# Attention with two heads in the two halves of the partitions, and the two row-maximum matmuls of a step side by side

**Profiler page.** The page is one execution under the profiler, slowest core; times in us unless marked ns, Lnnn a source line. Parts: engine busy times, 40 slices in busy tenths (PEclk is TensorE's granted clock), DMA queues, the critical chain, the costliest instruction groups (busy, mean ns, idle before and its releaser), DMA issues. The chain is left out here.

```text
span 2163.2 us, 27098 instructions
## 1 busy us (share of the span) xinstructions
PE 1948.3 (90%) x8488; PEld 1299.6 (60%) x8488; DVE 1271.5 (59%) x2111; ACT 855.8 (40%) x1247; POOL 384.6 (18%) x408
## 2 busy tenths in 40 slices
PE   3999996999999599998699999789999985999998
PEld 1777774555555377776477777544444432777776
DVE  6555556556553555655655555467676655655555
ACT  3433342445445344333343343215464563433433
POOL 5000004323230500000600000222232306100000
PEclk8999997899999799999699999869999997999999
DMA  4000003111110300000300000121121204000000
GB/s 150 1 1 1 0 0 92 48 42 48 37 50 3 110 1 1 0 0 26 107 1 1 1 0 0 41 57 44 35 50 34 49 3 133 1 10 11 0 10 10
DMA packets 37484, 65.34 MB, mean 30 GB/s; under 512 B 14240, under 2 KB 15152, under 8 KB 37296
## 3 DMA queue, kind: packets, MB, share of 16 engines
q1 hardware_dynamic: 29200, 54.83, 8.9%
q0 software_dynamic: 8192, 9.47, 1.7%
HBM read 33.04 MB, written 2.10 MB: 16 GB/s over the span
## 5 line engine op out<-in xcount | busy, mean ns | idle before, releaser
L76 PE MATMUL pair_b<-x_hi,f_w_hi 128*128 128x512 f32 x992 | 412.8, 416 | 0.0
L614 DVE TENSOR_TENSOR f_hidden<-f_hidden,pair_b 128x512 f32<-128x512 f32 x248 | 170.2, 686 | 392.2 <-PE pair_b L78 347.4
L458 ACT ACTIVATE f_hidden<-pair_b 128x512 f32<-128x512 f32 x248 | 148.3, 598 | 623.3 <-PE pair_b L78 622.9
L77 PE MATMUL pair_b<-x_lo,f_w_hi 128*128 128x512 f32 x992 | 394.0, 397 | 0.0
L78 PE MATMUL pair_b<-x_hi,f_w_lo 128*128 128x512 f32 x992 | 392.7, 396 | 0.0
L1231 DVE TENSOR_REDUCE a_neg_max<-pair_a 128x1 f32<-128x512 f32 (+3 forms) x512 | 293.8, 586 | 76.4 <-PE pair_a L892 51.1
L1108 ACT ACTIVATE a_probs<-pair_b 128x1024 f32<-128x1024 f32 (+3 forms) x256 | 218.3, 859 | 188.5 <-PE pair_b L907 100.7
L889 PE MATMUL pair_a<-a_k_stack,a_q_stack 96*128 96x512 f32 (+3 forms) x512 | 228.5, 456 | 34.9 <-DVE a_neg_max L1231 15.5
L76 PEld LDWEIGHTS pair_b<-x_hi,f_w_hi 128*128 128x128 f32 x992 | 190.5, 192 | 55.9 <-issue 14.2
L76 PE MATMUL pair_a<-f_hid_hi,f_w_hi 128*128 128x512 f32 x496 | 212.4, 428 | 11.9 <-ACT f_hid_hi L430 6.6
L77 PEld LDWEIGHTS pair_b<-x_lo,f_w_hi 128*128 128x128 f32 x992 | 190.5, 192 | 46.1 <-issue 7.7
(11 more groups left out here) (140 smaller groups left out, 2547.3 us busy)
## 6 DMA issues: line engine op xcount, KB each, us to landing
f_raw<-in_ffn SPq DMA_DIRECT2D x62, 384.0 KB, 3.8
a_q_stack<-a_qk_hi SPq DMA_DIRECT2D x256, 36.0 KB
a_k_stack<-a_qk_hi SPq DMA_DIRECT2D x128, 36.0 KB
a_k_stack<-a_qk_lo POOLq DMA_DIRECT2D x128, 36.0 KB, 2.0
a_k_stack<-a_qk_hi POOLq DMA_DIRECT2D x128, 36.0 KB, 2.0
a_q_stack<-a_qk_lo SPq DMA_DIRECT2D x128, 36.0 KB
x<-in_x SPq DMA_DIRECT2D x4, 512.0 KB, 6.2
a_probs<-in_wqk SPq DMA_DIRECT2D x4, 512.0 KB, 4.5
```

The source lines that it names most:

```text
L76: pe.matmul(out, w_hi, x_hi, start=start, stop=False)
L77: pe.matmul(out, w_hi, x_lo, start=False, stop=False)
L458: act.activation(act_g[k % 2], psg[k % 2], ACT.Silu).then_inc(act_made, 1)
L614: dve.tensor_tensor(act_g[k % 2], act_g[k % 2], psu[k % 2], ALU.mult).then_inc(up_used, 1)
```

**Starting point.**

| | us |
|---|---|
| measured, median of 3 | 2159.81 |
| span of the profiled execution | 2163.2 |
| TensorE matmul records | 1948.3 (90%) |
| VectorE busy | 1271.5 (59%) |
| ScalarE busy | 855.8 (40%) |
| GpSimd busy | 384.6 (18%) |
| L889, row-maximum matmuls, x512 | 228.5 |
| L904, score matmuls, x512 | 173.8 |
| L1231, VectorE row maxima, x512 | 293.8 |
| L1108, ScalarE exponentials, x256 | 218.3 |

**Reference program.**

```python
q, k, v = (proj(Wq, bq), proj(Wk, bk), proj(Wv, bv))       # (b, 16, 512, 16)
scores = jnp.einsum('bhqd,bhkd->bhqk', q, k) / jnp.sqrt(jnp.float32(HD))
scores = scores + slopes[:, None, None] * distances        # first attention only
scores = jnp.where(causal, scores, jnp.finfo(scores.dtype).min)   # first attention only
attn = jax.nn.softmax(scores, axis=-1)
ctx = jnp.einsum('bhqk,bhkd->bhqd', attn, v)
return ctx @ Wo + bo
```

**Modification.** The three stacked products of a head now stand without gaps, 54 rows, and two heads share a tile: heads 0 and 1 of a group at partitions 0 to 53, heads 2 and 3 at partitions 64 to 117. Score matmuls contract over 54 rows, those of half 0 or of half 1. A pair in `scores` is now one head of each half, with both mask matmuls behind both score matmuls. The two units of row maxima of a step are again one head of each half, and both stand ahead of `scores`. The stacks aren't cleared any more at the start, and the copies of the row maxima into the stack are four a group in place of three, as they leave out the middle product and go by halves.

```diff
@@ -50,7 +50,8 @@
 HG = H // G
 ROW_M, ROW_A, ROW_D = 0, 1, 2
 ROWS = ROW_D + HD
-STACK = 96
+HALF = 64
+STACK = 3 * ROWS
 RANK = 16
 NEG = -1e30
 SLOTS = G * TT * HG // 2
@@ -65,7 +66,7 @@
 QK_SLOTS = (4, 12, 20, 27)
 
 SYNC_STACKED, POOL_STACKED = 16 * 4 * HG, 16 * 2 * HG
-MAX_STACKED = 16 * 3
+MAX_STACKED = 16 * 4
 
 
 ROUTER_STEPS = ((0, 2, 4, 11), (0, 3, 8, 15))
@@ -692,7 +693,7 @@
         qk = [sb(f"{n}_all", [P, S], F32) for n in "qk"]
         qk_hi = sb("qk_hi", [P, 2, 2, S], F32R)
         qk_lo = sb("qk_lo", [P, 2, 2, S], F32R)
-        stack = [sb(f"{n}_stack", [STACK, G, HG, S], F32R) for n in "qk"]
+        stack = [sb(f"{n}_stack", [P, G, 2, S], F32R) for n in "qk"]
         neg_max = sb("neg_max", [P, 2, TT, HG], F32)
         max_hi = sb("max_hi", [HG, S], F32R)
         max_lo = sb("max_lo", [HG, S], F32R)
@@ -719,7 +720,6 @@
         loaded = sem("loaded")
         w_hi_made = sem("w_hi_made")
         w_split = sem("w_split")
-        set_up = sem("set_up")
         bias_made = sem("bias_made")
         ln = sh.norm
         a_full = sem("a_full")
@@ -768,13 +768,20 @@
                     return 2 * g + t - at
             return None
 
-        def stack_group(eng, which, rows, g, done):
-
-            for row in rows:
-                src = {0: qk_hi, 32: (qk_hi, qk_lo)[which], 64: (qk_lo, qk_hi)[which]}[row]
+        def rows_of(half, term=0, count=STACK):
+
+            return slice(HALF * half + ROWS * term, HALF * half + ROWS * term + count)
+
+        def stack_group(eng, which, terms, g, done):
+            for term in terms:
+                src = (qk_hi, (qk_hi, qk_lo)[which], (qk_lo, qk_hi)[which])[term]
                 for j in range(HG):
-                    eng.dma_start(stack[which][row:row + ROWS, g, j].bitcast(F32),
+                    eng.dma_start(stack[which][rows_of(j // 2, term, ROWS), g, j % 2].bitcast(F32),
                                   src[32 * j:32 * j + ROWS, which, g % 2].bitcast(F32)).then_inc(done, 16)
+
+        def head_of(n):
+
+            return n // 2 % 2 + 2 * (n % 2)
 
         with nc.Block() as block:
             @block.sync
@@ -791,20 +798,19 @@
                     for dst, src in ((slope, "slope"), (ramp, "ramp"), (mask_in, "masks")):
                         sp.dma_start(dst[:], dram[src]).then_inc(loaded, 16)
 
-                sp.wait_ge(set_up, 2)
-
                 def stack_qk(g, groups):
 
                     sp.wait_ge(parts_ready, groups)
                     stack_group(sp, 1, (0,), g, sync_stacked[g % 2])
-                    stack_group(sp, 0, (0, 32, 64), g, sync_stacked[g % 2])
+                    stack_group(sp, 0, (0, 1, 2), g, sync_stacked[g % 2])
 
                 def stack_max(m, g):
 
                     sp.wait_ge(max_lo_made, m + 1)
-                    for row, src in ((0, max_hi), (32, max_hi), (64, max_lo)):
-                        sp.dma_start(stack[0][row:row + 1, g].bitcast(F32), src[:].bitcast(F32)
-                                     ).then_inc(max_stacked, 16)
+                    for term, src in ((0, max_hi), (2, max_lo)):
+                        for half in range(2):
+                            sp.dma_start(stack[0][rows_of(half, term, 1), g].bitcast(F32),
+                                         src[2 * half:2 * half + 2].bitcast(F32)).then_inc(max_stacked, 16)
 
                 def chunk(b, last):
                     for g in range(G):
@@ -824,9 +830,6 @@
 
             @block.gpsimd
             def _(pool):
-                for which in range(2):
-                    pool.memset(stack[which][:].bitcast(F32), 0.0).then_inc(set_up, 1)
-
                 def split_lo(b, n):
                     which = n % 2
                     pool.wait_ge(qk_hi_made, 2 * G * b + n + 3)
@@ -838,10 +841,8 @@
 
                     pool.wait_ge(qk_lo_made, made)
                     pool.sem_inc(parts_ready, 1)
-                    stack_group(pool, 1, (32, 64), g, pool_stacked[g % 2])
-
-
-                pool.wait_ge(set_up, 2)
+                    stack_group(pool, 1, (1, 2), g, pool_stacked[g % 2])
+
 
                 for g in range(G):
                     stack_k(g, 2 * g + 4)
@@ -882,12 +883,13 @@
 
                 def max_scores(unit, g, n, parity):
 
-                    q, j = n // HG, n % HG
+                    q, j = n // HG, head_of(n)
                     use_a(unit)
                     out = ps_a[parity]
                     end = k_end(q)
-                    ins = pe.matmul(out[:, 0:end], stack[0][:, g, j, q * P:(q + 1) * P], stack[1][:, g, j, 0:end],
-                                    start=True, stop=not causal)
+                    rows = rows_of(j // 2)
+                    ins = pe.matmul(out[:, 0:end], stack[0][rows, g, j % 2, q * P:(q + 1) * P],
+                                    stack[1][rows, g, j % 2, 0:end], start=True, stop=not causal)
                     if causal:
                         ins = pe.matmul(out[:, q * P:end], mask[:, 0], mask[:, 1], start=False, stop=True)
                     ins.then_inc(a_full, 1)
@@ -899,12 +901,13 @@
                     pe.wait_ge(b_taken, B_UNITS * m + u + 1)
                     lo = q_start(k)
                     for half in range(2):
-                        j = 2 * pair + half
-                        out = ps_b[u % 2][:, half]
-                        ins = pe.matmul(out[:, lo:S], stack[1][:, g, j, k * P:(k + 1) * P],
-                                        stack[0][:, g, j, lo:S], start=True, stop=not causal)
-                        if causal:
-                            ins = pe.matmul(out[:, lo:lo + P], mask[:, 0], mask[:, 2], start=False, stop=True)
+                        rows = rows_of(half)
+                        ins = pe.matmul(ps_b[u % 2][:, half, lo:S], stack[1][rows, g, pair, k * P:(k + 1) * P],
+                                        stack[0][rows, g, pair, lo:S], start=True, stop=not causal)
+                    if causal:
+                        for half in range(2):
+                            ins = pe.matmul(ps_b[u % 2][:, half, lo:lo + P], mask[:, 0], mask[:, 2], start=False,
+                                            stop=True)
                     ins.then_inc(b_full, 1)
 
                 def attend(m, g, k):
@@ -916,7 +919,7 @@
                     lo = q_start(k)
                     for j in range(HG):
                         ins = pe.matmul(ps_o[32 * j:32 * (j + 1), lo:S], v_one[:, k, HG * g + j],
-                                        probs[:, (2 * k + j // 2) % PROBS, j % 2, lo:S], start=(k == 0),
+                                        probs[:, (2 * k + j % 2) % PROBS, j // 2, lo:S], start=(k == 0),
                                         stop=(k == TT - 1), tile_position=(0, 32 * j), skip_group_check=True)
                     ins.then_inc(pv_made, 1)
 
@@ -1014,16 +1017,13 @@
                                 p, here, each = g % 2, g // 2 + 1, G // 2
                                 pe.wait_ge(sync_stacked[p], each * SYNC_STACKED * b + here * SYNC_STACKED)
                                 pe.wait_ge(pool_stacked[p], each * POOL_STACKED * b + here * POOL_STACKED)
-                            unit, parity = next_a()
-                            max_scores(unit, g % G, 2 * u, parity)
+                            for n in (2 * u, 2 * u + 1):
+                                unit, parity = next_a()
+                                max_scores(unit, g % G, n, parity)
                         if t % 8 == 0:
 
                             pe.wait_ge(max_stacked, MAX_STACKED * (m + t // 8 + 1))
                         scores(m + t // 8, t // 8, t % 8)
-                        if t < end:
-                            unit, parity = next_a()
-                            max_scores(unit, g % G, 2 * u + 1, parity)
-
                         k = (t - 3) // 2
                         if t % 2 == 1 and k >= 0:
                             attend(m + k // TT, k // TT, k % TT)
```

**Outcome.** The edit cost 7.6% of the run time.

The kernel after takes 2327.78 us, median of 4 runs (2310.12 to 2332.42), against 2160.71 us for the kernel before, run beside it. The ratio is 1.0762, with a 95% interval of 1.0719 to 1.0804: 167 us slower, outside the range that was given and on the other side.

What follows compares the result with a forecast made beforehand. No single engine sets the pace; TensorE's stream comes first in the causal stretch, and TensorE and VectorE take turns without a mask. 2160 - 17 + 19 + 6 - 18 = 2150 us, range 2105 to 2190.

Steps and rivals of the forecast that it cites:

- The row maxima gain little there, for a mask matmul over all 128 rows still stands between them: Causal attention, row-maximum matmuls: little gain from overlap expected, no term of their own in the sum.
- A pair of scores with its masks falls from 0.7 to 0.45 us, 17 us kept: Causal attention, score pairs: overlap saves 0.2 us on average over 128 steps, 26 us, two thirds kept.
- The strongest way to the other side: the changes between half and full rows drain the array, about 2185 us: Rival: row halves don't overlap or height changes drain the array, leaving only new waits; 0.37 chance of slower overall.
- The order costs 25 us: Second row maximum ahead of scores: about 19 us behind projections (64 steps), 6 us ahead of attends without a mask.
- 18 us come back where there is no mask: Attention without a mask: a score pair shrinks from 0.61 to 0.4 us, returning perhaps 18 us on TensorE's own stretches.
- The dropped memsets don't lie on the path: Clearing of the stacks at the start: dropping it was given no term in the sum.

**Why the prediction was wrong.**

The main cause of the 167 us is the height of the score matmuls (row maxima included) in the causal attention: 54 rows, between mask matmuls of 128 rows. Each change between the two heights costs time on TensorE. Two comparisons show it. With the three products stacked to 54 rows and nothing else changed, one head a tile and the old order, the kernel took 2404.1 us, and with 12 rows of zeros added, 66 rows, 2201.6 us; from one 128-column score matmul with its mask to the next it was 0.42 us at 54 rows and 0.18 us at 66, both at 2.4 GHz. And when the masks of the changed kernel were cut to 54 rows of the same half, it fell from 2327.8 to 2222.0 us, and its causal attention from 466.3 to 355.8 us. The Trainium skill, in "TensorEngine Tiling (Array Packing)", under Key Properties, says: "Mode switching requires drain: Changing tiling mode (not just tile) drains the TensorE". The trace agrees, with 0.42 against 0.18 us; that the two heights are two modes is read from the price, which is there at 54 rows and gone at 66. The second cause is the new order, 48 us when it was made alone.

Point by point:

- **"The row maxima gain little there, for a mask matmul over all 128 rows still stands between them": the step that failed most.** The mask between them was seen, and the row maxima were put at nothing. They lost: at 2.4 GHz a row maximum of 384 columns with its mask went from 0.32 to 0.54 us. The causal attention has 256 of them, which makes about 58 us at the full clock (an estimate from 0.22 to 0.23 us each).
- **"A pair of scores with its masks falls from 0.7 to 0.45 us, 17 us kept": wrong.** The two matmuls did overlap, but the holes around the masks ate the gain. At 2.4 GHz a pair of 512 columns with both masks went from 0.73 to 0.65 us, and one of 128 columns from 0.38 to 0.47 us; over the four widths nothing is left. At 1.2 GHz a pair of 384 columns did gain, 1.12 to 0.95 us. With masks of equal height two row maxima of 512 columns, masks included, took 0.38 us. The Trainium skill's page "TensorE: Matmul & The Clock Gate", under "Measured speedup vs the span model", prices a pack at one matmul plus about 4 ns for each further tile; the last figure comes near that, as one matmul of this width with its mask took 0.35 to 0.37 us.
- **"The strongest way to the other side: the changes between half and full rows drain the array, about 2185 us": the mechanism was named, its price was not.** It was taken as the loss of a gain, and not as a new cost. A step of the causal attention has six such changes, and there are 128 steps. The old order with the packing alone took 2274.8 us, 114 us over the kernel before and 102 of them in the causal attention.
- **The granted clock was left out.** The sum worked at the old pace, and in the causal attention the clock fell from 0.93 to 0.70. Of the 136 us added there, 20 came with the order alone and about 58 are the row maxima at full clock; the rest, 55 to 60 us, is then what the lower clock costs (an estimate, as part of the time is spent waiting for VectorE). Holes and a low clock went together in part only: with 54 rows, one head a tile and a hole at every mask it was 0.68, with the packing and the old order 0.75, without height changes at the masks 0.83. But with four height changes a step in place of six it was 0.84, no lower than without them. What sets it isn't shown.
- **"The order costs 25 us": right in kind, half in size.** The old 96-row stacks with both row maxima ahead of the scores took 2208.6 us, 48 us more than before. In the attention without a mask alone it was 28 us, where TensorE's wait ahead of the row maxima grew from 21.0 to 38.4 us. The wait behind a projection was foreseen; what the sum left out is that VectorE too finds its next unit later (23.8 to 35.1 us idle), as the step keeps only two banks for the row maxima.
- **"18 us come back where there is no mask": wrong as a net gain.** There the packing with the old order took 421.1 against 404.1 us, 17 us more, of which some 8 us may be variation between executions. The overlap is real, but two things worked against it: the clock was 0.86 in place of 0.93, and TensorE waited longer for VectorE ahead of the row maxima (32.7 against 21.0 us). Why the clock is lower there isn't settled: at 66 rows, unpacked and with no overlap, it was 0.86 as well. With the new order the packing cost nothing more in this attention: 430.8 to 439.1 us in three kernels with it, 432.2 us with the order alone.
- **"The dropped memsets don't lie on the path": wrong by about 5 us.** The first mask matmul of the causal attention starts at 361.5 us, where it was 367.2 us with the memsets; from the end of the FFN to it, the four kernels with memsets took 40.4 to 41.9 us and the four without 35.9 to 36.4. VectorE's cast of the mask, at 336.6 us and in the middle of GpSimd's second memset (333.56 to 340.48 us), took 4.14 us and ended 0.2 us behind that memset; without it the cast took 0.36 us. In the other attention no such gain is to be seen.

```profile
L1198 DVE CAST a_mask<-a_mask_in x1: 4137/4137/4137, 336.6 to 336.6; 128x384 bf16<-128x384 f32 x1
```

```profile
L1198 DVE CAST a_mask<-a_mask_in x1: 359/359/359, 336.1 to 336.1; 128x384 bf16<-128x384 f32 x1
```

(Both are lines of the mask's tile: instruction, count, shortest, median and longest duration in ns, first and last start; the kernel before, then the kernel after.)

**What to carry to other kernels.**

Before matmuls are packed into halves of the array, list what stands between them: each neighbour of another height costs, here 0.23 us at 2.4 GHz for every matmul with a full-height mask behind it, and packing pays only where the stream keeps one height for long or the odd ones are gathered. Count this for every matmul that takes the new height, not only for those that are meant to overlap. If a contraction is compacted for other reasons, some rows of zeros that keep it in the arrangement of its neighbours can be worth far more than they cost, 202 us here. And leave room in the range for the clock that TensorE is granted: here the causal attention lost 136 us, where the new order and the holes at full clock make some 78 by the estimate above.

**What the runs showed that was not expected.**

- The granted clock fell though TensorE's records covered more of the time: 450.2 of 466.3 us at 0.70, against 311.5 of 330.4 us at 0.93. The cover of the records says little of what the array does.
- The clock may depend on the rows, zeros included. 66 rows in place of 96, with the same 54 rows of data, the same order and the same pace at full clock (0.18 us), gave 0.87 in place of 0.93 in the causal attention, and 352.5 x 0.87 and 330.4 x 0.93 are both about 307 us, as if those 22 us were all clock. It is one pair of kernels, the profiled execution of the 66 rows was the slowest of four, and the data also stand on other partitions, so the reason isn't shown.
- A cast on VectorE that ran while GpSimd cleared a large tile took 4.1 to 4.4 us in the four kernels with the memset, and 0.36 us in the four without.
